# Moving a 512-token attention tile and an FFN block between the stages of an eight-core transformer layer

## The diff under test

TW becomes 512, so the lone attention stage and the first `phase2` take one tile; the mixed stage takes three tiles of attention and one FFN block of 512 tokens, and for each `yield` of the FFN it takes `ratio` of the attention (here 3 * 8 * 34 = 816 over 216, so 4). The remaining 1536 tokens form two regions, 1024 and 512 wide; each has its own `phase2` and its own FFN pass.

```diff
-        TW = 512 if S <= 4096 else min(1024, T)
+        TW = 512 if T >= 1024 else T
         qms_a = list(range(TW // 512))
         qms_b = list(range(TW // 512, T // 512))
+        regions = []
+        tpos = TW
+        while tpos < T:
+            w = min(1024, T - tpos)
+            regions.append((tpos, w))
+            tpos += w
...
         if qms_b:
+            nmid = len(qms_b) * 8 * (S // 128 // 2 + 2)
+            nffn = (TW // 512) * 216
+            ratio = max(1, round(nmid / max(nffn, 1)))
...
                 while mid_alive or ffn_alive:
                     if mid_alive:
-                        try:
-                            next(g_mid)
-                        except StopIteration:
-                            mid_alive = False
+                        for _ in range(ratio):
+                            try:
+                                next(g_mid)
+                            except StopIteration:
+                                mid_alive = False
+                                break
...
-        if qms_b:
+        if regions:
             scope_lnB = ExitStack()
-            ln2tB = scope_lnB.enter_context(nc.sbuf_tensor("ln2tB", [128, NCD * TW], BF16))
-            self.phase2(TW, TW, ln2tB)
+            ln2tBs = [scope_lnB.enter_context(
+                nc.sbuf_tensor(self.u("ln2tB"), [128, NCD * w], BF16)) for _, w in regions]
+            for (t0r, w), lt in zip(regions, ln2tBs):
+                self.phase2(t0r, w, lt)
             self.barrier()
             scope_o.close()
-            for t0f in range(TW, T, 1024):
-                for _ in self.gen_phase3(t0f, min(1024, T - t0f), ln2tB, TW, TW):
+            for (t0r, w), lt in zip(regions, ln2tBs):
+                for _ in self.gen_phase3(t0r, w, lt, t0r, w):
                     pass
```

## The computation

```python
w = jax.nn.sigmoid(q k^T * 64**-0.5);  w = w / (w.sum(-1) + 1e-6)
x = x + layernorm(attention(layernorm(x)) @ Wo.T)
h = silu(f @ w1.T * s1) * (f @ w2.T * s2)        # f = layernorm(x), 1024 -> 4096
h = gelu(h @ h1.T * hs1)                         # 4096 -> 4096
h = gelu(h @ h2.T * hs2)                         # 4096 -> 4096
x = x + layernorm(h @ w3.T * s3)                 # 4096 -> 1024
```

## Where the time went without the edit

| | before |
|---|---|
| median of 4 runs | 7273.36 us (7240.92 to 7829.26) |
| profiled execution, its own time | 7243.79 us |
| span of its slowest core (core 5) | 7242.2 us |
| spans of the 8 cores | 7188.3 to 7242.2 us |
| mean granted TensorE clock, core 5 | 0.867 |
| TensorE busy | 5478.3 us (76%) |
| ScalarE busy | 2880.3 us (40%) |
| VectorE busy | 808.3 us (11%) |

### One profiled run, no edit

How to read it: one execution, slowest core, us unless ns; L and a number is a source line. 1 busy time by engine, 2 the same in 40 slices (tenths; PEclk the granted TensorE clock), 3 DMA queues, 4 the chain that set the end, 5 groups by cost and what they waited for, 6 DMA issues and landing times.

```text
span 7242.2 us, 66510 instructions; the slowest of 8 cores (7188.3 to 7242.2 us)
## 1 busy us (share of the span) xinstructions
PE 5478.3 (76%) x22776; PEld 2117.3 (29%) x22776; DVE 808.3 (11%) x659; ACT 2880.3 (40%) x2554; POOL 321.3 (4%) x565
## 2 busy tenths in 40 slices
PE   3735353537888788768999867999986868999996
PEld 1312121212222222223333322333331223444442
DVE  2213030300000000311000010100001222000002
ACT  2010000006777677266666548566655310000000
POOL 0000000000000000001000001000000001000000
PEclk6867676768999899779999988999998889999997
DMA  5354536351111111235666534665652144344443
GB/s 142 31 60 77 50 88 40 87 28 54 50 52 49 62 50 51 67 76 95 133 119 123 117 76 75 111 123 118 124 104 65 39 91 67 73 76 76 76 76 79
DMA packets 171855, 570.24 MB, mean 79 GB/s; under 512 B 20256, under 2 KB 85792, under 8 KB 130976
## 3 DMA queue, kind: packets, MB, share of 16 engines
q0 software_dynamic: 71504, 329.55, 30.4%
q1 hardware_dynamic: 100048, 236.44, 10.3%
HBM read 802.49 MB, written 50.72 MB: 118 GB/s over the span
## 4 chain that ended last, share of the span: by engine, by line
PE 58%; DMA 22%; ACT 9%; issue 6%; DVE 5%; SPq 0%; ACTq 0%; DVEq 0%; POOLq 0%
PE psG L904 23%; DMA V_sc<-vvo 10%; PE psO L602 9%; PE psS L563 9%; ACT wtil L575 6%; PE psF L859 4%; DMA kbuf<-K_sc 4%; PE psP L355 3%; PE psW L941 3%; DMA xs<-xT 3%; DMA wfb<-h 2%; DMA wfb<-w 2%; DMA y1f<-y_sc 1%; PE psA L706 1%; PE psP L381 1%
## 5 line engine op out<-in xcount | busy, mean ns | idle before, releaser
L575 ACT ACTIVATE wtil<-psS 128x1024 bf16<-128x1024 f32 (+1 forms) x1728 | 1937.9, 1181 | 962.4 <-PE psS L563 958.7
L904 PE MATMUL psG<-fb,wfb 128*128 128x512 bf16 x8192 | 1826.8, 381 | 36.6 <-DMA wfb<-h 24.6
L563 PE MATMUL psS<-qbuf,kbuf 64*128 64x512 bf16 x4096 | 936.2, 399 | 521.5 <-DMA kbuf<-K_sc 344.2
L904 PEld LDWEIGHTS psG<-fb,wfb 128*128 128x128 bf16 x8192 | 801.8, 98 | 1026.6 <-issue 86.3
L602 PE MATMUL psO<-wtil,vbuf 128*65 128x512 bf16 x4096 | 1088.4, 397 | 4.2 <-DMA vbuf<-V_sc 3.2
L406 PE MATMUL psV<-wvb,lnb 128*128 128x512 bf16 x1024 | 338.9, 506 | 379.6 <-DVE vvo L418 368.8
L602 PEld LDWEIGHTS psO<-wtil,vbuf 128*65 128x65 bf16 x4096 | 396.7, 113 | 643.4 <-issue 403.6
L563 PEld LDWEIGHTS psS<-qbuf,kbuf 64*128 64x128 bf16 x4096 | 227.1, 95 | 1171.5 <-issue 1095.4
L299 ACT ACTIVATE sq<-xs 128x2048 bf16<-128x2048 f32 x32 | 61.0, 1908 | 1091.9 <-DMA xs<-xT 1091.9
L623 DVE COPY rs_row<-psO 1x512 f32<-1x512 f32 x64 | 43.8, 685 | 2858.0 <-PE psO L602 2856.8
L575 ACT ACT_TABLE_LOAD x193 | 247.6, 1283 | 279.1 <-PE psS L563 277.9
(11 more groups left out here) (107 smaller groups left out, 2305.3 us busy)
## 6 DMA issues: line engine op xcount, KB each, us to landing
wfb<-h POOLq DMA_DIRECT2D x192, 1024.0 KB, 8.8
vbuf<-V_sc SPq DMA_DIRECT2D x512, 130.0 KB, 3.2
xs<-xT SPq DMA_DIRECT2D x64, 1024.0 KB, 5.2
kbuf<-K_sc SPq DMA_DIRECT2D x32, 2048.0 KB, 8.1
wfb<-w POOLq DMA_DIRECT2D x192, 256.0 KB, 3.9
wfb<-w POOLq DMA_DIRECT2D x24, 1024.0 KB, 9.3
V_sc<-vvo POOLq DMA_DIRECT2D x64, 260.0 KB, 24.6
K_sc<-kvo POOLq DMA_DIRECT2D x32, 512.0 KB, 2.9
```

The lines of the kernel that those rows point to most:

```text
L563: inst = e.matmul(psS[hh][:, j * QM:(j + 1) * QM], kbuf[kp][b:b + 64, (k0 + j) * 128:(k0 + j + 1) * 128], self.qbuf[b:b + 64, hp_ * T + q0 ...
L575: self.emit("act", lambda e, w=w, hh=hh, n=nk: e.activation(wtil[w][:, 0:n * QM], psS[hh][:, 0:n * QM], AF.Sigmoid, scale=ATT_SCALE), wait ...
L904: inst = e.matmul(psF[p][:, tt * NT:(tt + 1) * NT], wfb[b][:, ic * 128:(ic + 1) * 128], s[:, ic * th + tt * NT: ic * th + (tt + 1) * NT], ...
```

## Timing with the edit

The kernel now needs 9.3% more time.

The changed kernel is slower: the ratio of its time to that of the kernel before is 1.0926, with a 95% interval of 1.0846 to 1.1006. Its profiled execution took 7926.2 us, with a span of 7924.6 us; core 5, which is used in all that follows, has 7924.2 us after and 7242.2 us before, so 682 us more.

The account below looks back on a forecast made before the run. Dependent hand-overs, more than any full engine, were taken to set the pace where the change acts. The terms summed as 7242 - 649 - 75 + 95 + 115 + 840 = about 7570 us, shaded to 7540 us, range 7410 to 7640 us.

Parts of the forecast that it names:

- the exchange of stages: Lone attention halves, -649 us; first normalisation stage halves, about -75 us; an extra 512-token normalisation at the end, +115 us.
- The lone pass: Added FFN pass over 512 tokens: about 840 us with final normalisation, against 603 us for the block hidden in the mixed stage.
- 8.1 us a block: 64 and then 8 blocks cost 580 us: Hidden layers of the added FFN pass: 8.7 us landing, 6.9 us matmuls and 0.5 us, turned in pairs over two buffers.
- The 218 us for the small loads: Added FFN pass, w1 and w2: 64 small weight loads (3.9 us) take about 3.4 us each.
- The mixed stage: 24 head pairs and one FFN block take 2040 + 603 us plus tail, against 2566 us before: about +95 us.
- the two kinds of work simply add up: Mixed stage: 85 us a head pair plus about 603 us an FFN block, whose matmuls alone are 611 us.
- The tail: End of the mixed stage: some 20 us beyond its head pairs and FFN block.
- The other side: Mixed stage packs nearly to TensorE's 1944 us floor, about 2100 us; time near 7010 us; faster by over 1%: 0.07.
- The shading: Whole kernel: about 7570 us lowered to 7540 us, because attention may cover part of the sparser FFN pieces.

## Looking back

### Why the prediction had the direction right and the size wrong

**The main cause.** The change moves one FFN block of 512 tokens out of a stage where it shared TensorE with attention into a pass of its own, which takes 893 us; the lone attention tile that is saved for it is worth 648 us, and the normalisation stages cost 22 us more in all. To that comes that the mixed stage, with one FFN block less but one attention tile more, grew by 398 us. Of these, 323 us come from the rule that puts four attention steps between two FFN pieces (a piece is what the FFN records at one turn, 8 matmuls at w1 and w2 and 16 at the hidden layers): with one step between pieces, and nothing else changed, the stage took 2643 instead of 2966 us and the kernel 7660 us. Most of the 323 us is the cost of ScalarE's changes of function, which TensorE then has to wait out: with no change of function in the stage, four steps cost only 95 us more than one (2682 against 2587 us).

**Direction and the exchange of stages: right.** The prediction said slower, for the reason that a lone 512-token pass costs more than the lone attention it replaces. The lone attention fell by 648 us (predicted 649), and the normalisation stages came to +22 us (predicted +40).

**The lone pass: right in mechanism, short by 53 us.** The step "8.1 us a block: 64 and then 8 blocks cost 580 us", from landing time plus matmuls over two buffers, met 539 + 65 = 604 us from the first to the last matmul of those layers. The 218 us for the small loads of w1 and w2 met 220 us, but with some luck: the sum that gave 8.1 us gives about 3.1 us for a small load (3.9 us to landing, 8 matmuls at 0.217 us, 0.5 us, over two buffers), where the prediction wrote 3.4 us without a working. The rest, the start and the final normalisation, took 69 us where it had left 42 us. That loads with two buffers set the pace is shown by a third buffer in this pass alone: 729 instead of 893 us, and waits for hidden weights of 4.2 instead of 74.8 us.

**The mixed stage: the step that failed.** The prediction took 85 us a head pair alone and 603 us an FFN block out of the mixed stage before, and held that "the two kinds of work simply add up": with 20 us of tail 2663 us, against 2966 us measured, 303 us short and the greater part of the whole miss (the sum stood at about 7570 us, core 5 took 7924 us). For the old spacing the sum holds after the change too: with one step between pieces the stage took 2643 us. It had fitted the stage before because gains and losses cancelled there. These are the key loads that open the seven head pairs beside the first block, and the one after them, in the kernel before (start, us, what):

```profile
3114.08 8.11 DMA kbuf<-K_sc
3306.65 9.29 DMA kbuf<-K_sc
3437.85 7.95 DMA kbuf<-K_sc
3612.68 9.09 DMA kbuf<-K_sc
3792.52 8.06 DMA kbuf<-K_sc
3967.92 10.12 DMA kbuf<-K_sc
4146.95 10.91 DMA kbuf<-K_sc
4313.79 9.33 DMA kbuf<-K_sc
```

With a piece after every step, TensorE was full at the hidden layers and attention ran beside it at less than its lone price. A stretch there (busy times as in the earlier trace rows, TensorE first, its granted clock third from the end):

```profile
3460.00:3600.00 140.00, 139.58 (x672) 56.76 (x671) 0.00 (x0) 99.53 (x99) 7.42 (x14) 1.00 0.61 117
```

The 33 steps of a head pair with 33 pieces took 175 to 180 us, where 85 us and 33 pieces of 16 matmuls at 0.217 us add up to 200 us. At w1 the same 33 steps took 193 us (some 10 us of it the start of the stage), where 8 matmuls a piece add up to 142 us: each piece there ends in a silu, and ScalarE loads two tables for it. The last head pair, with the end of w3 and the final normalisation, took 167 us, some 40 us over its sum. So about 90 us were lost, and as much was gained, most of it at the hidden layers. With four steps between pieces that gain is gone: a head pair at the hidden layers takes about 120 us where 8.25 pieces and 85 us add up to 114 us, and one at w1 129 us where they add up to 99 us.

**What the loss is.** ScalarE loads tables before each of the 96 silu and gelu calls of the block and again for the attention's sigmoid after it, 192 loads of 1283 ns, 246 us. With sigmoid in place of both, and four steps between pieces as in the change, the stage took 2682 us, 284 us less (255 to 270 us on the other cores) and within 20 us of the sum predicted. With one step between pieces the same replacement gave 56 us (2643 to 2587 us). So the loads cost little while TensorE has an FFN piece to work on during them (nothing that shows at the hidden layers; the 56 us fell at w1, 1.75 us for each of its 32 silus), and more than their own length where it has only scores that wait for ScalarE. With four steps the functions' changes brought 157 us more of such waits, and 108 us more of busy time for the same matmuls at a lower granted clock (0.88 against 0.93).

"ScalarE: Activation LUTs" in the Trainium skill, section "What ACT_TABLE_LOAD costs", gives 1283 ns for a load, as the trace has it, and about 1380 ns for a drain beside it. The changed kernel's trace shows no such interval, and the measurement decides: in a w1 piece the second load starts at 2607.82 us, as the silu that began at 2607.12 us for 0.69 us ends, and the sigmoid starts 1.30 us after that load began.

**The tail.** The 20 us of tail were too few: four steps a piece use up the attention 107 us before the FFN block ends. With sigmoid in place of silu and gelu, the part of the stage before this tail took 2580 us, as much as the whole stage with one step between pieces (2587 us), which has no tail. By these sizes the tail is what the spacing costs beside the switches; no run tested it alone.

**The other side.** The strongest way to a faster kernel, a mixed stage packed to TensorE's floor of 1944 us (about 2100 us with the key loads), did not come about in any run: without switches and with one step, the stage took 2587 us. 17 of its 24 head pairs then ran without any FFN piece beside them at about 84 us each, 1429 us, as one block's 232 pieces do not reach further. Spreading the block over more, smaller pieces was not tried.

**The shading.** 30 us were taken off the sum because attention might cover the sparser pieces. The mixed stage shows the contrary, 303 us over its sum, and the range ended some 285 us below the result.

### What to carry to other kernels

A price per unit read from a stage where two kinds of work are interleaved holds only for that interleaving: before it is used for another mix, see in the timeline which engine is full beside which piece, and price the pieces by layer (in the kernel before, w1, w2 and hidden layers cost 193, 131 and about 178 us a head pair, attention included) rather than by the stage's mean. Where ScalarE switches functions within such a stage, record work for TensorE that depends on neither function right behind each switch; thinning that work out to balance two streams exposes the switches. Weights that are streamed for half as many tokens need deeper buffering, since a block's matmuls halve and the landing time does not (8.7 us for 1 MB in the 1024-token pass of the kernel before, 8.6 us in the lone pass).

### What the runs showed of the hardware

- With four attention steps between pieces, a switch of function and back cost more than its two loads of 1.28 us each: at w1, 129 against 98 us a head pair with some 8 pieces, about 4 us a piece. With a piece after every step, switches at the hidden layers cost nothing that shows: 178 to 181 us a head pair with them, 176 to 185 us without. The wait of TensorE that it causes (3.02 us) is followed by matmuls at half speed (1.92 instead of 1.05 us for four), so a wait is paid for again after it has ended: the granted clock was 0.50 in the 6.7 us after it. Over a head pair at w1 it was 0.83, and 0.98 without the switches.
- More loads in flight landed later one by one (10.1 instead of 8.6 us for 1 MB, 4.8 instead of 4.1 us for 256 KB) and still brought more in all, 134 instead of 109 GB/s over the pass.
